# Routed experts: a fixed region per expert, a router in four groups with the scatter behind it, and outputs added by indirect DMA

## The diff under test

The three blocks become two. `Core.clear` and `store_residual` go, and with them the clears and the final gather.

- `tokens_by_expert` has a fixed region of 18 tiles for each expert and rows of 260 elements (1040 B): 256 features, the token's two weights, which expert is its first, and its number. A token's slot no longer needs the counts of all tokens.
- The router works through groups of 2, 4, 4 and 6 batches. `choose(i)` and `place(i)` are made per group while later batches run; POOL scatters the group's rows when its slots are there. `finish` works out the bounds and the slots of 256 zero rows behind each expert's last row, which POOL writes in the second block (`pads`), two indirect DMAs per expert.
- SP stores X to `out` within the first block.
- In the second block DVE multiplies y by the token's weight, and POOL adds it to `out` by two indirect DMAs per tile with an add. SP only loads rows. The weights of later experts are loaded from ACT's queue.

```diff
@@ routed_experts, first block
+    GROUPS = (2, 4, 4, 6)
+        gathered = nc.dram_tensor("tokens_by_expert", [E * SPAN, ROW], F32, kind="Internal").ap()
 SP
+                    sp.dma_start(ids[:, :], dram["L3f_ids"]).then_inc(c_in, 16)
+                    sp.dma_start(region_start[:, :], dram["L3f_regions"].partition_broadcast(P)).then_inc(c_in, 16)
...
                     load_expert(sp, 0)
                     load_expert(sp, 1)
+                    sp.dma_start(dram["out"].rearrange("b (j p) d -> p (b j) d", p=P), X[:, :, :]).then_inc(out_in, 16)
 ACT
+                    for b in range(B):
+                        act.wait_ge(xT_full, b + 1)
+                        if b >= 2:
+                            act.wait_ge(l_full, b - 1)
+                        nc.scalar.activation(xT[b % 2][:, :, :], pX[b % 2][:, :].rearrange("p (c s) -> p c s", c=KC),
+                                             ACT.Copy).then_inc(xT_ready, 1)
+                        i = group_of[b]
+                        if i and b == first_of[i] + 1:
+                            over_experts(i - 1)
+                            over_chosen(i - 1)
 DVE
+                    def normalize(b):
+                        for j in range(TB):
+                            t = TB * b + j
+                            ins = nc.vector.tensor_scalar(XN[:, t, 0:D], X[:, t, :], core.mean[:, t:t + 1],
+                                                          core.rstd[:, t:t + 1], ALU.subtract, ALU.mult)
+                        ins.then_inc(xn_ready, 1)
...
+                    def choose(i):
+                        dve.wait_ge(l_full, first_of[i] + nb)
...
+                    def place(i):
+                        dve.wait_ge(counted, i + 1)
+                        then_wait(nc.vector.tensor_copy(per[:, :, 0:n], pT[:, 0:n * E].rearrange("p (t e) -> p e t", e=E)))
+                        for e in range(E):
+                            ins = nc.vector.tensor_tensor_scan(cum[:, e, 0:n], keep[nb][:, e, :], per[:, e, 0:n], 0.0,
+                                                               ALU.mult, ALU.add)
...
+                    for b in range(2, B):
+                        normalize(b)
+                        i = group_of[b]
+                        if i and b == first_of[i] + 1:
+                            choose(i - 1)
+                        if i and b == first_of[i] + 2:
+                            place(i - 1)
+                    choose(len(GROUPS) - 1)
+                    place(len(GROUPS) - 1)
+                    finish()
 PE
+                    pe.wait_ge(ones_ready, 1)
+                    transposes(0)
+                    pe.wait_ge(c_in, 96)
+                    for b in range(B):
+                        if b + 1 < B:
+                            transposes(b + 1)
+                        logits(b)
+                        i = group_of[b]
+                        if i and b == first_of[i] + 1:
+                            count(i - 1)
+                    count(len(GROUPS) - 1)
 POOL
-                    pool.wait_ge(core.cleared, 32)
-                    pool.wait_ge(slots_ready, 2)
+                    for i, nb in enumerate(GROUPS):
+                        pool.wait_ge(slots_ready, 2 * i + 2)
+                        for t in range(TB * first_of[i], TB * (first_of[i] + nb)):
+                            for k in range(2):
+                                pool.indirect_dma_start(gathered, bass.IndirectOffsetOnAxis(ap=slot[k][:, t:t + 1], axis=0),
+                                                        XN[:, t, :], None).then_inc(scattered, 16)
+                    pool.wait_ge(pads_ready, 1)
+                    pool.wait_ge(scattered, 16 * 2 * NT)
@@ second block
 SP
+                    for e in range(E):
+                        lo, n = expert_range(sp, e)
+                        sp.wait_ge(pads_in[e % 2] if e else added, 16 * TB * max(1, (e + 1) // 2))
+                        with sp.Fori(0, n) as i:
+                            sp.wait_ge(T_full, lo + i + 1)
+                            sp.wait_ge(meta_taken, lo + i + 1)
+                            load_rows(i + REGION * e)
 POOL
+                    pads(0)
+                    pool.wait_ge(out_in, 16)
+                    for e in range(E):
+                        lo, n = expert_range(pool, e)
+                        if e + 1 < E:
+                            pads(e + 1)
+                        with pool.Fori(0, n) as i:
+                            pool.wait_ge(y_ready, lo + i + 2)
+                            nc.gpsimd.tensor_tensor(turn[:, :], pad_rows[0:1, 0, 0:1], pad_rows[0:1, 0, 0:1], ALU.add)\
+                                .then_inc(turned, 1)
+                            for j in range(TB):
+                                pool.indirect_dma_start(out_rows, bass.IndirectOffsetOnAxis(ap=token[:, j:j + 1], axis=0),
+                                                        y[:, j, :], None, compute_op=ALU.add).then_inc(added, 16)
+                    pool.wait_ge(added, (lo + n) * 32 + 32)
 ACT, behind an expert's tiles
+                        if e + 2 < E:
+                            act.wait_ge(y_ready, lo + n + 1)
+                            act.wait_ge(w_in[e % 2], 48 * (e // 2 + 1))
+                            load_expert(act, e + 2)
 DVE, per tile behind its four hT chunks
+                            dve.wait_ge(turned, s + 1)
+                            dve.wait_ge(added, s * 32 + 32)
+                            nc.vector.tensor_copy(token[:, :], token_id)
+                            dve.wait_ge(y_full, s + 1)
+                            for j in range(TB):
+                                ins = nc.vector.tensor_tensor(y0[:, j, :], pY[j][:, 0:D], b2[e % 2][:, :], ALU.add)
+                            ins.then_inc(y_biased, 1)
+                            dve.wait_ge(y_biased, s + 1)
+                            for j in range(TB):
+                                ins = nc.vector.tensor_scalar(y[:, j, :], y0[:, j, :], w_tok[:, j:j + 1], None, ALU.mult)
+                            ins.then_inc(y_ready, 1)
+                            take_meta(s + 1)
@@ third block, clear and store_residual
-        third = ExitStack()
...
-        store_residual(core)
```

More of the change, by code:

```diff
@@ L46, in __init__ @@
         self.ident_b = ctx.enter_context(nc.sbuf_tensor("ident_b", [P, P], BF16))
-        self.gathered = nc.dram_tensor("tokens_by_expert", [(MAX_TILES + 1) * TILE, D], F32, kind="Internal").ap()
-        self.expert_out = nc.dram_tensor("expert_outputs", [MAX_TILES * TILE, D], F32, kind="Internal").ap()
-        self.cleared = ctx.enter_context(nc.semaphore("cleared"))
         self.zeros = ctx.enter_context(nc.sbuf_tensor("zero_row", [P, D], F32))
-    def clear(self, eng):
-        def zero(dst):
-            eng.dma_start(dst.rearrange("(r p) d -> p r d", p=P),
-                          self.zeros[:, :].unsqueeze(1).to_broadcast([P, dst.shape[0] // P, D]))\
-               .then_inc(self.cleared, 16)
-        zero(self.gathered)
-        zero(self.expert_out[2 * B * S // TILE * TILE:, :])
 def load_residual(core):
@@ L160, in _ @@
                     first = i
-def store_residual(core):
-    nc, X = core.nc, core.X
-    with nc.semaphore("out_stored") as out_stored, nc.Block() as block:
-        @block.sync
-        def _(sp):
-            sp.dma_start(core.dram["out"].rearrange("b (j p) d -> p (b j) d", p=P), X[:, :, :])\
-              .then_inc(out_stored, 16)
-            sp.wait_ge(out_stored, 16)
 def attention(core, tag, dh, w_q, w_k, w_v, w_o, scale, b_q=None, b_k=None, b_v=None, b_o=None,
@@ L408, in _ @@
             restack(B - 1, 1)
-            if clear:
-                core.clear(sp)
         n_small = 16 * (1 + sum(1 for x in (b_q, b_k, b_v, b_o, gate) if x) + (2 if gamma else 0))
@@ L813, in _, with narrow_attention @@
                 issue(B, name, (B - 1) % 2, B - 1, None)
-def narrow_attention(core, tag, w_q, w_k, w_v, w_o, scale, b_q=None, b_k=None, b_v=None, b_o=None, clear=False):
+def narrow_attention(core, tag, w_q, w_k, w_v, w_o, scale, b_q=None, b_k=None, b_v=None, b_o=None):
     nc, X, dram = core.nc, core.X, core.dram
@@ L3464, in build @@
         norm_params(core, "L0x_norm")
-        narrow_attention(core, "L0x", "L0_wq", "L0_wk", "L0_wv", "L0_wo", 0.25, "L0_bq", "L0_bk", "L0_bv", "L0_bo", clear=True)
+        narrow_attention(core, "L0x", "L0_wq", "L0_wk", "L0_wv", "L0_wo", 0.25, "L0_bq", "L0_bk", "L0_bv", "L0_bo")
         norm_params(core, "L0f_norm")
@@ L3538 @@
         "L3f_Wg": a["L3_ffn_Wg"], "L3f_bg": a["L3_ffn_bg"], "L3f_prefer": np.arange(8, 0, -1).astype(np.float32),
+        "L3f_ids": np.ascontiguousarray(np.arange(NT * P).reshape(NT, P).T).astype(np.float32),
+        "L3f_regions": (np.arange(EXPERTS) * 18 * TILE).astype(np.float32),
         "L3f_tri": (np.arange(P)[:, None] < np.arange(P)[None, :]).astype(np.float32),
```

686 lines of the change are left out of this document (344 added, 342 removed).

## The program it belongs to

```python
gate_scores = softmax(x @ Wg + bg)                    # 8 experts
topk_scores, topk_idx = top_k(gate_scores, 2)
top_probs = softmax(topk_scores)
expert_out[e] = relu(x @ W1[e] + b1[e]) @ W2[e] + b2[e]   # 256 -> 1024 -> 256
x = x + sum over the two chosen e of top_probs * expert_out[e]
```

## Where the time went without the edit

| what | us |
|---|---|
| median of 3 runs | 3731.34 |
| profiled execution, its own time | 3738.46 |
| span of the profile | 3736.6 |
| PE busy | 2890.6 (77%) |
| DVE busy | 1960.3 (52%) |
| POOL busy | 789.9 (21%) |
| mean granted TensorE clock | 0.889 |

### Profiler output for the unedited kernel

The page is one execution under the profiler, slowest core; times in us unless marked ns, Lnnn a source line. Parts: engine busy times, 40 slices in busy tenths (PEclk is TensorE's granted clock), DMA queues, the critical chain, the costliest instruction groups (busy, mean ns, idle before and its releaser), DMA issues. The chain is left out here.

```text
span 3736.6 us, 50737 instructions
## 1 busy us (share of the span) xinstructions
PE 2890.6 (77%) x18646; PEld 1986.2 (53%) x18646; DVE 1960.3 (52%) x4246; ACT 1187.2 (32%) x2391; POOL 789.9 (21%) x660
## 2 busy tenths in 40 slices
PE   2899984658766799999999735489997419999980
PEld 1555542337554466666666433355554418887870
DVE  3677758975823555555555589566664301111113
ACT  0444443543530233333333334144443101111110
POOL 0445540001300111111111100044443150000005
PEclk8999997889857899999999878699999559999995
DMA  5555660010000100000000000456562121112114
GB/s 124 111 102 106 117 182 33 0 51 1 4 1 0 55 7 7 6 4 7 6 4 4 26 0 0 85 106 110 111 112 33 65 79 60 61 58 76 58 42 129
DMA packets 169950, 200.49 MB, mean 54 GB/s; under 512 B 24064, under 2 KB 145696, under 8 KB 169760
## 3 DMA queue, kind: packets, MB, share of 16 engines
q1 hardware_dynamic: 163616, 181.13, 20.8%
q0 software_dynamic: 6144, 16.79, 1.4%
HBM read 137.58 MB, written 60.29 MB: 53 GB/s over the span
## 5 line engine op out<-in xcount | busy, mean ns | idle before, releaser
L1442 POOL TENSOR_TENSOR L2x_halves_sum<-L2x_probs 128x512 f32<-128x512 f32 x128 | 163.3, 1275 | 933.2 <-ACT L2x_probs L1456 933.2
L3380 PE MATMUL L3f_pY<-L3f_W,L3f_hT 128*128 128x256 f32 x1184 | 271.6, 389 | 0.0
L3372 PE MATMUL L3f_pH<-L3f_xgT,L3f_W 128*128 128x256 f32 x1184 | 263.5, 381 | 0.8 <-ACT L3f_xgT L3391 0.8
L1137 DVE TENSOR_REDUCE L3x_mx<-L3x_pS 128x2 f32<-128x512 f32 x256 | 171.0, 687 | 158.0 <-PE L3x_pS L1258 157.8
L3380 PEld LDWEIGHTS L3f_pY<-L3f_W,L3f_hT 128*128 128x128 f32 x1184 | 229.6, 197 | 31.6
L1137 DVE TENSOR_REDUCE L0x_mx<-L0x_pS 128x2 f32<-128x512 f32 x256 | 170.9, 687 | 138.7 <-PE L0x_pS L1258 138.5
L3372 PEld LDWEIGHTS L3f_pH<-L3f_xgT,L3f_W 128*128 128x128 f32 x1184 | 226.2, 191 | 32.2 <-issue 1.2
L1023 ACT ACTIVATE L3x_probs<-L3x_pT 128x512 f32<-128x512 f32 x256 | 151.4, 597 | 267.9 <-PE L3x_pT L1274 267.6
L1023 ACT ACTIVATE L0x_probs<-L0x_pT 128x512 f32<-128x512 f32 x256 | 151.1, 600 | 254.9 <-PE L0x_pT L1274 254.6
L1000 POOL TENSOR_TENSOR L3x_halves<-L3x_probs 128x512 f32<-128x512 f32 x128 | 165.0, 1289 | 258.2 <-ACT L3x_probs L1023 257.5
L1000 POOL TENSOR_TENSOR L0x_halves<-L0x_probs 128x512 f32<-128x512 f32 x128 | 164.6, 1290 | 231.3 <-ACT L0x_probs L1023 230.6
(11 more groups left out here) (563 smaller groups left out, 6424.0 us busy)
## 6 DMA issues: line engine op xcount, KB each, us to landing
L0x_k_stack<-L0x_k_parts_dram SPq DMA_DIRECT2D x128, 128.0 KB, 4.8
L3x_k_stack<-L3x_k_parts_dram SPq DMA_DIRECT2D x128, 128.0 KB, 4.8
L3f_W<-in_L3f_W SPq DMA_DIRECT2D x16, 1024.0 KB, 7.5
L0x_q_stack<-L0x_q_parts_dram SPq DMA_DIRECT2D x32, 384.0 KB, 5.8
L3x_q_stack<-L3x_q_parts_dram SPq DMA_DIRECT2D x32, 384.0 KB, 6.1
tokens_by_expert<-zero_row SPq DMA_DIRECT2D x1, 10496.0 KB, 36.5
L3f_xg<-tokens_by_expert SPq DMA_DIRECT2D x38, 256.0 KB, 2.7
expert_outputs<-L3f_y SPq DMA_DIRECT2D x37, 256.0 KB, 2.2
```

The lines of the kernel that those rows point to most:

```text
L1137: nc.vector.tensor_reduce(mx[:, :, i], pS[n % 2][:, :].rearrange("p (j s) -> p j s", j=TB), AX.X, ALU.max).then_inc(max_done, 1)
L1442: nc.gpsimd.tensor_tensor(halves_sum[n % 2][:, :, :], probs[n % 2][:, :, 0, :], probs[n % 2][:, :, 1, :], ALU.add).then_inc(halved, 1)
L3372: ins = nc.tensor.matmul(pH[c % 4][:, 0:TILE], W1[par][:, kc, c * P:(c + 1) * P], xgT[:, kc, :], start=kc == 0, stop=kc == KC - 1)
L3380: ins = nc.tensor.matmul(pY[j][:, 0:D], hT[:, c, j * P:(j + 1) * P], W2[par][:, c, :], start=c == 0, stop=c == HCH - 1)
```

## A guess before measuring

PE bound the expert tiles, but 191 of the last layer's 849 us left PE and PSUM copies idle. Gains 33.6 + 18 + 95 = 146.6 us took the profiled 3738.5 to 3591.9, adjusted towards the median to 3588 us, range 3562 to 3640.

## Measured

Faster: a run takes 3.9% less time than it did.

The kernel after took 3570.5 us (median of four, 3556.55 to 3589.59) beside 3731.57 us for the kernel before (four, 3714.09 to 3733.42). The ratio on record is 0.9611, with a 95% interval of 0.9563 to 0.966; the two medians by themselves give 0.957. That is 145 to 161 us, or 4%, faster. The forecast was 3588 us in a range of 3562 to 3640.

What follows compares the result with a forecast made beforehand.

Steps and rivals of the forecast that it cites:

- router and scatter, to the first row load: Last layer's start: scatters run behind the grouped router, first row load at 139.5 us instead of 173.1, 33.6 us gained.
- tiles: Expert tiles: steady tiles unchanged, six changes of expert cheaper with weights on ACT's queue, 18 us gained (0 to 24).
- end: After the last pY: 8.1 us in place of 103.0 us, 95 us gained (91 to 97).
- rival 5: Router: the scatter does not run behind it, as POOL's issues stop while DVE works; 51 us more, 3639 us; chance 0.03.
- Nothing per tile: Steady expert tiles: DVE's longer chain and the adds stay hidden, so a tile still takes 14.25 us.
- ACT's stall: Changes of expert: ACT issues weights and loads registers before the first hT, so PE stalls 1.9 us at each.
- the clock loss of 0.8 us: Changes of expert: PE's matmuls run slower, taken as 0.8 us per change, between 0 and 1.6 us.
- Rival 2: Changes of expert: no gain, as queues share DMA engines or ACT's stall costs as much; 3606 to 3620 us; chance 0.15.
- 3 us of landing, 1 us to the end: After the last y: the adds land in 3 us and the kernel ends 1 us later, within the 8.1 us.
- Rivals 4 and 6: Expert tiles: row load late each tile, 3613 to 3662 us (0.10); adds bound tiles, 3777 us at 16 us landing (0.05).
- DVE waiting for `added`: Expert tiles: a sign that the prediction is wrong, if DVE waits there for the adds to land.
- The clears: Before the last layer: the two clears held nothing up, so removing them is worth 0.

Runs made afterwards that it cites:

- range_read_early: ahead_groups_4444 with ACT reading the next expert's range before it waits for y and issues the weights: 3560.19 us, ratio 0.9596.
- weights_on_sp: The kernel after with later experts' weights issued by SP again, ahead of the rows: 3622.41 us, ratio 0.9744.
- ahead_groups_4444: The kernel after with DVE normalizing two batches further ahead and router groups of 4, 4, 4, 4: 3572.63 us, ratio 0.9599.
- paced_by_4: ahead_groups_4444 with each scatter waiting until the scatter four before it has landed: 3569.38 us (one execution).
- pause_after_8: range_read_early with scatters in rows of eight, each row waiting until the eight before have landed: 3551.82 us, ratio 0.9569.
- paced_by_1: ahead_groups_4444 with each scatter waiting until the one before it has landed: 3627.57 us (one execution).
- adds_plain: The kernel after with the indirect DMAs of y to out as plain writes, without the add: 3553.54 us (one execution).
- adds_x4: The kernel after with four pairs of adds a tile, three into extra DRAM tensors: 3745.77 us (one execution).

## Looking back

### Why the prediction was right

By its own steps, the predicted and the measured gain:

| step | predicted | measured |
|---|---|---|
| router and scatter, to the first row load | 33.6 | 31.8 |
| tiles | 18 | 27.6 |
| end | 95 | 89.8 |
| last layer | 146.6 | 149.2 |

The sum is right to 3 us because two misses cancel: 9.6 us too little in the tiles, 7 us too much in the other two. That is luck. The medians differ by 161.1 us, and the time is 17.5 us below the forecast; the 12 us above the layer's gain lie within what an unchanged stage does to a single execution (24 to 30 us), and I put them down to nothing.

**Router and scatter.** The slots were forecast at 30, 52, 74 and 97 us and came at 27, 47, 74 and 99. The first two groups went faster than the sum of their steps: DVE waited 3.6 us for the counts in place of 4.7. The third group and the fourth lost that again through the waits of 9.6 and 4.0 us beside the scatters, which no step had. The end of the scatter, 127.4 us, came at 129.2, and the block change with the pads took 12.1 us as forecast (POOL's first instruction after 8.0 us, the pads 4.2 us, for 7.1 and 5). The assumption that one scatter is always 1.267 us held; rival 5 (POOL's issues stop while DVE works) was the wrong way round: it is the other engines that stand still.

**Tiles.** "Nothing per tile" was right: 14.25 us, no wait of PE or DVE in a steady tile. The mechanism of the changes was right too, and its size was off twice. ACT's stall was 1.4 us (1.9 forecast), and the clock loss of 0.8 us did not come: the clock in the tiles is 0.99 where it was 0.97, where PE no longer stands idle for rows. And a change in the kernel before cost more than the 5.7 us of the forecast: the steps from pY to pY are 19.8 to 22.0 us at the six changes, 6.4 us over 14.25 in the mean. What the forecast left out are the four transposes behind the wait, 1.12 us at five of the changes and 0.66 at one where they take 0.44; its 4.1 us of waiting and 1.6 us of slower matmuls were right. The rows were to land 7.5 us into pH, in shares with the first weight DMA; in range_read_early they landed 7.9 us into it, and the packets show the sharing. Rival 2, by which nothing is gained at the changes, is refuted by the 27.6 us and by weights_on_sp: 42.4 us.

**End.** The step that failed is "3 us of landing, 1 us to the end". The adds land 2.2 us after the end of their issue, but the span ends 7.9 us after it, so 5.7 us are left behind the landing. The kept trace names what stands there: POOL's DRAIN, 5.29 us. At the change of block it is the same: the last scatter, issued at 2988.62, lands at 2991.1, POOL's DRAIN takes 5.28 us, and ACT begins the next block 5.8 us after the landing. The kernel before had it too: 8.1 us from the last scatter's issue to the first row load, with a DRAIN of 5.28 us in them. I had used these rows for the change of block and not for the end. The issues were 1.56 us and not 0.95, 1.2 us more with the step between them; landing and end together were 3.9 us more than forecast.

**Rivals 4 and 6.** No row load came late in a steady tile. The adds' own landing is 3.8 us in the median in the kernel after, and the period that they would set is 7.6 us. The prediction named DVE waiting for `added` as a sign of being wrong: it did, at the six changes (10.8 us in all), where the prediction saw no wait, but nothing followed from it. Two figures of these rivals do not come out of their own rows. A landing of 16 us is 6.35 us a tile over 14.25, 3823 us and not 3777. And a row load of 6.01 us that goes out at 3141.29 is 1.05 us late for 3146.25, not 0.8, so rival 4 begins at 3621 us.

**The clears.** They were costed at nothing. No run tried them by themselves. The stage that holds them took 559.1 and 557.0 us in the kernel before, and 554.1 to 566.6 us in the kernels without clears, so there is no gain larger than that spread.

**What stays open.** Why engines stand still beside an unbroken row of scatters is not known. The runs show when it happens (beside rows of 16 scatters and more at 1.27 us; one wait of 3.7 us with a pause after eight, none with one after each, none without scatters beside the router) and that it is not the number of open transfers. The end of POOL's row is not what frees an engine: some waits end 0.8 to 5 us after it, others in the middle of a row (2924.44 and 2941.94 in ahead_groups_4444, 2932.85 in paced_by_4). Late fetching of the waiting engine's instructions is not it either where the records can be read, for the engine starts 0.02 us after the recorded update. DVE's own update came late as well: in the kernel after its scans end at 2952.18 and their update is recorded at 2956.19. That the recording of the profile has a part in it was not excluded. The trace has only 359 of the 1024 landing updates of the scatters in the kernel after, 291 in paced_by_4 and 741 in pause_after_8, but all 1024 in paced_by_1, and updates of the engines are missing in the same stretches. Why POOL's DRAIN at the end of the block is longer in adds_plain is open too. As to a faster kernel, range_read_early and pause_after_8 have 8 us less in the last layer than the kernel after; the whole times, 0.9596 [0.9564, 0.9627] and 0.9569 [0.9518, 0.962], cannot be told from 0.9611 and 0.9597.

### What to carry to other kernels

Rows that a tensor engine needs soon should not stand on one queue behind a large load of weights: issued behind it on one queue they took 9.9 us and cost 38.8 us of waits and a slower PE, on a queue of their own 6.1 us. Where POOL issues a long row of indirect DMAs beside other engines, look for waits with a releaser "remote", and price the end of a block at some 8 us after the issue of its last indirect DMA, most of it POOL's DRAIN. Before comparing two profiles, compare a stage whose code did not change: here one differed by up to 30 us between executions of one kernel.

### What the runs showed of the hardware that I had not expected

- Beside an unbroken row of indirect DMAs on POOL, ACT and DVE stood still for 4.0 to 27.0 us in front of data that by the profile was ready; with a pause after eight issues one wait of 3.7 us was left.
- An accumulating indirect DMA of 128 rows of 1 KB is issued in 1.56 us and landed 3.8 us after its start (8.6 us beside 2 MB of weights); a plain one of 1040 bytes a row in 0.96 and 2.5 us.
- From the end of the last indirect DMA's issue to POOL's first instruction of the next block, or to the end of the span, 7.7 to 8.3 us pass in the kernels with indirect adds, but for the ends of adds_x4 (7.4) and adds_plain (9.3). Most of it is a DRAIN of POOL behind the landing: 5.28 to 5.29 us, and 4.88 and 7.42 us at the ends of those two.
- Two queues share the DMA engines packet by packet: with 2 MB of weights on ACT's queue, issued 0.27 us earlier, the 256 packets of the rows ran among 234 to 329 packets of weights, with some 900 to 990 still to come.
- After a wait of 6.5 us in the mean the four transposes took 1.12 us and the 32 matmuls of pY 8.0 to 9.4 us (weights_on_sp), where they take 0.44 and 6.91 us without a wait: the price of such a wait is the wait and a third of it again.
